# A recommendation tower's top layers: scores summed along the row on VectorE, and products moved between steps

**Profiler page.** One profiled execution on the slowest core, in us unless ns is written; L12 is line 12 of the kernel. 1 busy time (PEld: TensorE's weight loads), 2 busy tenths in 40 slices (PEclk: granted clock), 3 DMA queues, 4 the chain that ended last, 5 costly groups with the idle time before them and its releaser, 6 DMA issues.

```text
span 173.6 us, 5283 instructions
## 1 busy us (share of the span) xinstructions
PE 149.1 (86%) x2181; PEld 101.7 (59%) x2181; DVE 110.7 (64%) x255; ACT 86.6 (50%) x220; POOL 103.5 (60%) x112
## 2 busy tenths in 40 slices
PE   0398999988866889996799999979998998899995
PEld 0293545455545556645668757666965656484693
DVE  0763593998477878659287947777887459641511
ACT  2103855045786576545436747546647456822231
POOL 6778777777777777777777777777777300000000
PEclk9999999999975999999789999999999999999999
DMA  5947667484321345111111112111121100000000
GB/s 158 312 154 226 178 198 182 112 179 107 84 45 27 83 103 189 40 26 30 26 30 28 30 26 35 23 32 25 26 30 26 23 4 4 0 4 6 0 0 0
DMA packets 6965, 12.21 MB, mean 70 GB/s; under 512 B 2445, under 2 KB 2701, under 8 KB 6718
## 3 DMA queue, kind: packets, MB, share of 16 engines
q1 hardware_dynamic: 3470, 8.41, 16.3%
q0 software_dynamic: 3328, 3.41, 10.5%
q10 hardware_dynamic: 144, 0.05, 0.1%
HBM read 11.87 MB, written 0.00 MB: 68 GB/s over the span
## 4 chain that ended last, share of the span: by engine, by line
POOL 54%; PE 21%; issue 18%; DMA 3%; ACT 2%; DVE 1%; POOLq 1%; ACTq 0%; DVEq 0%
POOL emb L330 53%; PE po L433 4%; PE pv L388 2%; PE ph L495 2%; PE ph L470 2%; PE pg L405 2%; DMA emb<-table,idx 1%; PE pw L377 1%; DMA first<-starts 1%; PE po L439 1%; PE pg L420 1%; PE ph L506 1%; PE pq L357 1%; PE pw L482 1%; POOLq L91 1%
## 5 line engine op out<-in xcount | busy, mean ns | idle before, releaser
L330 POOL DMA_INDIRECT emb<-table,idx x104 | 100.2, 964 | 32.2 <-issue 31.2
L938 DVE TENSOR_REDUCE vary<-sq 128x16 f32<-128x512 f32 x32 | 20.4, 678 | 9.7 <-ACT sq L696 9.4
L377 PE MATMUL pw<-sel,emb 128*128 128x192 f32 (+4 forms) x128 | 21.6, 312 | 1.4 <-DVE emb L930 1.3
L357 PE MATMUL pq<-g,embt 128*128 128x128 f32 x104 | 17.0, 308 | 5.8 <-ACT embt L679 5.7
L696 ACT ACTIVATE sq<-pv 128x512 f32<-128x512 f32 x32 | 17.3, 592 | 9.4 <-PE pv L388 9.3
L918 DVE TENSOR_TENSOR prod<-pq,emb 128x384 f32<-128x384 f32 (+1 forms) x16 | 9.5, 591 | 18.9 <-PE pq L357 18.9
L377 PEld LDWEIGHTS pw<-sel,emb 128*128 128x128 f32 x128 | 19.1, 190 | 4.0 <-DVE emb L930 2.9
L948 DVE TENSOR_TENSOR tt<-pv,invy 128x512 f32<-128x512 f32 x32 | 20.6, 687 | 0.6
L388 PE MATMUL pv<-wt,wvf 64*128 64x512 f32 x64 | 20.9, 686 | 0.0
L357 PEld LDWEIGHTS pq<-g,embt 128*128 128x128 f32 x104 | 14.7, 212 | 9.5 <-ACT embt L679 7.5
L405 PEld LDWEIGHTS pg<-tt 128*32 128x32 f32 x1024 | 11.2, 109 | 13.1 <-issue 12.7
(11 more groups left out here) (148 smaller groups left out, 204.3 us busy)
## 6 DMA issues: line engine op xcount, KB each, us to landing
wl<-wlt SPq DMA_DIRECT2D x8, 256.0 KB, 3.0
emb<-table,idx POOLq DMA_INDIRECT x104, 2.5
mw<-wlt SPq DMA_DIRECT2D x4, 256.0 KB
wb<-wlt SPq DMA_DIRECT2D x3, 256.0 KB, 3.6
w1s<-w SPq DMA_DIRECT2D x3, 256.0 KB, 2.7
b_sb<-pack_b SPq DMA_DIRECT2D x1, 648.5 KB, 7.4
dts<-denset SPq DMA_DIRECT2D x1, 512.0 KB, 6.1
w1s<-w SPq DMA_DIRECT2D x1, 512.0 KB, 8.0
```

Source lines behind the costliest of these rows:

```text
L330: pool.indirect_dma_start(emb[:, k, :], None, table, bass.IndirectOffsetOnAxis(ap=idx[:, k:k + 1], axis=0)).then_inc(gathered[u], 16)
L357: mm = pe.matmul(pq[:, c * P:(c + 1) * P], embt[u % 2][:, c * P:(c + 1) * P], g2[:, :], start=True, stop=True)
L377: mm = pe.matmul(pw[(t * UPT + mm_) % 2][:, (lo - UR * mm_) * PR:(hi - UR * mm_) * PR], lhs, sel[:, c, lo - b0:hi - b0, :].rearrange("p j ...
L938: dve.tensor_reduce(vary[u % 2][:, s * UR:(s + 1) * UR], sq[:, s, :].rearrange("p (b q) -> p b q", q=PR), AX.X, ALU.add).then_inc(vary_rea ...
```

**Timings so far.**

- median of three runs: 176.19 us (175.63 to 176.22)
- the profiled execution: 175.74 us
- its span in the trace: 173.6 us
- PE busy: 149.1 us (86%)
- DVE busy: 110.7 us (64%)
- POOL busy: 103.5 us (60%)
- ACT busy: 86.6 us (50%)
- indirect gathers, L330: x104, 100.2 us, mean 964 ns
- chain that ended last, by engine: POOL 54%; PE 21%; issue 18%; DMA 3%; ACT 2%; DVE 1%

**Computes.**

```python
e = jnp.stack([tbl_0[ids[:, 0]], ..., tbl_25[ids[:, 25]]], axis=1)      # 512 x 26 x 64
x = layer_norm(r_dense_t @ Wd.T, gd, bd)                                # 512 x 128
y = layer_norm(jnp.einsum('bnd,ed->bne', e, Ws), gs, bs)
y = jnp.einsum('bne,pn->bep', y, Wsi)
y = jnp.swapaxes(layer_norm(y, gsi, bsi), 1, 2)                         # 512 x 32 x 128
T = jnp.concatenate([x[:, None, :], y], axis=1)
Z = jnp.einsum('bnd,bmd->bnm', T, T)
z = layer_norm(Z[:, TRIL_I, TRIL_J] @ Wl.T, gl, bl)                     # flat product; 384 of 512 kept
h = jnp.concatenate([z, r_dense_t], axis=1)
h = jnp.maximum(h @ W_top1 + b_top1, 0.0)                               # first top layer, 512 wide
h = jnp.maximum(h @ W_top2 + b_top2, 0.0)                               # second top layer, 256 wide
y = h @ W_top3                                                          # the score, 512 x 1
```

**Change tried.** The second top layer's product is turned: the stationary operand is now the activations h1 and the moving one the weights, so that rows of the batch lie on partitions. Its bias, repeated over the partitions, is put into PSUM by ScalarE ahead of the product. One VectorE operation then takes the maximum with zero, multiplies by the repeated last weights and sums along the row to one column of scores per tile. The third top layer's products are gone; one transpose at the end turns the four columns into four rows, which one copy and one store send out. On PE, the flat products, first and second top layer of the tiles 0 and 1 stand up to one step sooner, and so do the ScalarE and VectorE pieces that follow them. Tile 2's second layer stands in one piece ahead of tile 3's transposes, and one of its first-layer blocks changes place with a shuffle. The dense part of tile 3's first layer is copied to PSUM by ScalarE where it was a product with the identity. One memset moves from GpSimd to VectorE, another from within the gathers to before them, and two wide VectorE operations of the setup are cut by chunk.

```diff
         ostd = sb("ostd", [P, 1])
         oinv = sb("oinv", [P, 1])
-        yrow = wl[0:1, 6, :]
+        rep = wl[:, 6, :]
+        ycol = sb("ycol", [P, NT])
+        yrow = wl[0:NT, 7, 0:TILE]
         zs = [dts[:, i, :].rearrange("p (g b) -> p g b", b=TILE) for i in range(2)]
         xn = sq[:, 0, :].rearrange("p (t e) -> p t e", e=E)
         h1p = wl[:, 1, :].rearrange("p (o b) -> p o b", b=TILE)
         h1 = wl[:, 2, :].rearrange("p (o b) -> p o b", b=TILE)
-        h2 = wl[:, 3, 0:H2].rearrange("p (o b) -> p o b", b=TILE)
+        h2 = wl[:, 3, 0:H2]
         zn = wl[:, 4, 0:USED]
...
 
             if t == NT - 1:
-                return (pq[:, 0:P], pw[0][:, 0:P], pw[1][:, 0:P], pv[:, 0, 0:P])[o]
+                return (pq[:, 2 * P:3 * P], pw[0][:, 0:P], pw[1][:, 0:P], pv[:, 0, 0:P])[o]
             return ph[:, o * P:(o + 1) * P]
 
-        def h2_sums(t, o):
-
-            if t == NT - 1:
-                return (ph[:, 0:P], po[:, 0:P])[o]
-            return ph[:, o * P:(o + 1) * P]
+        def h2_sums():
+
+            return ph[:, 0:H2]
 
...
             sp.dma_start(w2s[:, :, :], w2).then_inc(ld_w2, 16)
 
-            sp.wait_ge(y_ready, NT)
-            sp.dma_start(out, yrow[:, :]).then_inc(stored, 16)
+            sp.wait_ge(y_copied, 1)
+            sp.dma_start(out.rearrange("o (t b) -> (o t) b", b=TILE), yrow[:, :]).then_inc(stored, 16)
             sp.wait_ge(stored, 16)
...
             pool.memset(zx[:, :], 0.0).then_inc(cleared, 1)
             pool.wait_ge(cleared, 1)
+            pool.memset(zx[96:97, :], 1.0).then_inc(cleared, 1)
+            pool.wait_ge(cleared, 2)
             pool.memset(mx[:, :, :], 0.0).then_inc(cleared, 1)
-            pool.wait_ge(cleared, 2)
-            pool.memset(tt[:, :, PR + 1], 1.0).then_inc(cleared, 1)
             pool.wait_ge(cleared, 3)
...
                                             bass.IndirectOffsetOnAxis(ap=idx[:, k:k + 1], axis=0)
                                             ).then_inc(gathered[u], 16)
-                if u == 0:
-                    pool.memset(zx[96:97, :], 1.0).then_inc(cleared, 1)
 
...
                 pe.wait_ge(zn_ready, NT + c)
                 pe.transpose(zt_last(c), zn[:, c * P:(c + 1) * P], pa("ident")).then_inc(znt_done, 1)
-
-            def top1_dense():
-                t = NT - 1
-                pe.wait_ge(prod_ready, NU)
-                pe.wait_ge(wt_ready, NU)
-                pe.wait_ge(t_ready, 2 * NU)
-                for o in range(KH):
-                    pe.matmul(h1_sums(t, o), pa("ident"), dsum[:, o, t * TILE:(t + 1) * TILE], start=True, stop=False,
-                              skip_group_check=True)
 
...
                 for c in range(KD):
                     mm = pe.matmul(h1_sums(t, o), w1s[:, c, o * P:(o + 1) * P], znt[:, c, :],
-                                   start=(c == 0), stop=(c == KD - 1), skip_group_check=True)
+                                   start=(c == 0 and o == 0), stop=(c == KD - 1), skip_group_check=True)
                 mm.then_inc(h1_done, 1)
 
             def top1_last(c):
 
                 t = NT - 1
+                if c == 0:
+                    pe.wait_ge(dense_put, KH)
                 if c < KD - 1:
...
 
                 pe.wait_ge(h1_ready, t + 1 if t < NT - 1 else t + c + 1)
+                if c == 0:
+                    pe.wait_ge(b2_put, t + 1)
                 if t == 0 and c == 0:
                     pe.wait_ge(ld_w2, 16)
-                if t == NT - 1 and c == 0:
-                    pe.wait_ge(y_ready, t)
-                for o in range(H2 // P):
-                    mm = pe.matmul(h2_sums(t, o), w2s[:, c, o * P:(o + 1) * P], h1[:, c, :],
-                                   start=(c == 0 and (o == 0 or t == NT - 1)), stop=(c == KH - 1),
-                                   skip_group_check=True)
-                    if c == KH - 1 and (t == NT - 1 or o == H2 // P - 1):
-                        mm.then_inc(h2_done, 1)
-
-            def top3(t):
-                pe.wait_ge(h2_ready, t + 1)
-                for c in range(H2 // P):
-                    if t == NT - 1 and c:
-                        pe.wait_ge(h2_half, 1)
-                    mm = pe.matmul(ph[0:1, 0:P], pb("w3")[:, c:c + 1], h2[:, c, :],
-                                   start=(c == 0), stop=(c == H2 // P - 1))
-                mm.then_inc(y_done, 1)
+                mm = pe.matmul(h2_sums(), h1[:, c, :], w2s[:, c, :], start=False, stop=(c == KH - 1),
+                               skip_group_check=True)
+                if c == KH - 1:
+                    mm.then_inc(h2_done, 1)
+
+            def turn_scores():
+
+                pe.wait_ge(y_ready, NT)
+                pe.transpose(po[0:NT, 0:P], ycol[:, :], pa("ident")).then_inc(y_turned, 1)
+
+            def last_weights():
+
+                pe.wait_ge(setup_a, AS["wx"])
+                for i, (col, n) in enumerate((("b2", H2 // P), ("w3", H2 // P))):
+                    for o in range(n):
+                        mm = pe.matmul(ph[:, i * H2 + o * P:i * H2 + (o + 1) * P],
+                                       pb(col)[:, o:o + 1].broadcast_to([P, P]), pa("ident"),
+                                       start=(i == 0 and o == 0), stop=True, skip_group_check=True)
+                mm.then_inc(setup_pe, 1)
 
...
                 if i == 1:
                     zx_weights(3)
+                if i == 3:
+                    last_weights()
                 if 0 <= i + 1 < NU:
                     contract(i + 1)
                 if i == -1:
                     x_sums()
                     expand(0)
-                if 0 <= t and k == 1:
-                    flat_linear(t, 2)
-                if 0 < t and k == 2:
+                if 0 < t < NT - 1 and k == 0:
+                    top2(t - 1, 0)
+                    top2(t - 1, 1)
                     top2(t - 1, 2)
                     top2(t - 1, 3)
+                if 0 <= t and k == 1:
+                    flat_linear(t, 3 if inner else 2)
                 if inner and k == 2:
                     shuffle(i - 1)
                     z_transposes(t)
                 if inner and k == 3:
-                    top1(t, 0)
+                    top1(t, 2)
                 if i == NU - 1:
...
                 if i == NU:
                     top1(NT - 2, 2)
-                    top1(NT - 2, 3)
                 if 0 <= i - 1 < NU and not (inner and k == 2):
                     shuffle(i - 1)
-                if 0 <= t and k == 1:
+                if i == NU:
+                    top1(NT - 2, 3)
+                if t == NT - 2 and k == 1:
                     flat_linear(t, 3)
+                if inner and k == 2:
+                    top1(t, 0)
                 if inner and k == 3:
-                    top1(t, 1)
+                    top1(t, 3)
                 if 0 <= i + 2 < NU:
...
                     flat_linear(t, 0)
                     flat_linear(t, 1)
-                if 0 < t < NT - 1 and k == 0:
-                    top2(t - 1, 0)
-                    top2(t - 1, 1)
+                if inner and k == 0:
+                    flat_linear(t, 2)
                 if inner and k == 1:
                     flat_linear(t, 4)
-                if 0 < t and k == 2:
-                    top3(t - 1)
-                if inner and k == 3:
-                    top1(t, 2)
-                    top1(t, 3)
+                if inner and k == 2:
+                    top1(t, 1)
                 if i == NU - 1:
                     top1(NT - 2, 0)
                     top1(NT - 2, 1)
             flat_linear(NT - 1, 2)
             flat_linear(NT - 1, 3)
             flat_linear(NT - 1, 4)
-            top1_dense()
             top2(NT - 2, 0)
             top2(NT - 2, 1)
+            top2(NT - 2, 2)
+            top2(NT - 2, 3)
             z_transpose_last(0)
             z_transpose_last(1)
             z_transpose_last(2)
-            top2(NT - 2, 2)
-            top2(NT - 2, 3)
             top1_last(0)
             top1_last(1)
-            top3(NT - 2)
             top1_last(2)
             top2(NT - 1, 0)
             top2(NT - 1, 1)
             top2(NT - 1, 2)
             top2(NT - 1, 3)
-            top3(NT - 1)
+            turn_scores()
 
...
                 act.activation(h1[:, o, :], h1_sums(t, o), ACT.Relu).then_inc(h1_ready, 1)
 
-            def relu2(t):
-                act.wait_ge(h2_done, t + 1)
-                for o in range(H2 // P):
-                    last = act.activation(h2[:, o, :], ph[:, o * P:(o + 1) * P], ACT.Relu,
-                                          bias=pb("b2")[:, o:o + 1])
-                last.then_inc(h2_ready, 1)
-
-            def relu2_last():
-                act.wait_ge(h2_done, NT)
-                act.activation(h2[:, 0, :], h2_sums(NT - 1, 0), ACT.Relu, bias=pb("b2")[:, 0:1]).then_inc(h2_ready, 1)
+            def put_b2(t):
+                if t == 0:
+                    act.wait_ge(setup_a, AS["rep"])
+                else:
```

(101 more changed lines are left out.)

**Estimate beforehand.** Gathers on GpSimd were taken to bind up to about 130 us, then PE and its exchanges with ACT and VectorE. Terms 0.1 + 1.4 + 0.3 + 1.42 + 0.15 = 3.4 us took 176.2 to 172.8 us, range 170.9 to 175.0.

**After the run.** New time over old: 1.0319, so slower.

The changed kernel takes 182.12 us in the median (181.3 to 185.21) against 176.2 us before; the ratio is 1.0319, with a 95% interval of 1.0253 to 1.0384. It is slower by 3%, where 172.8 us was forecast. The profiled execution, 185.21 us, is a slow one (more than 1.5% above the fastest of its kernel), so its lengths are read step by step and not as a sum, and the medians, ranges and differences from here on leave such executions out, by which the change took 182.09 us (181.3 to 182.45).

What follows compares the result with a forecast made beforehand.

Steps and rivals of the forecast that it cites:

- work before the last gathers is hidden unless PE becomes late: Up to about 130 us: GpSimd's gathers bind, with 54% of the span, so earlier PE work is hidden.
- 0.1 us for all that happens before the last gathers: At 130.51 us: tile 1's whole second layer, 1.78 us, precedes the transposes, only 0.71 us of waiting absorbs it; gain 0.1.
- The way to a slower time that was named: Steps of tiles 0 and 1: ReLU and bias copy delay expands, PE some 4 us late, 177.0 us; slower 0.05.
- 1.4 for tile 1's second layer, its score product and the wait between: At 145.49 and 147.78 us: 0.89 and 0.60 us and the ReLU wait go; of about 2.4 us, 1.4 counted.
- 0.3 for the shuffle: Behind the gathers: putting the shuffle between two first-layer blocks saves about 0.3 us.
- 1.42 for tile 2's second layer and score product: At 164.70 and 167.38 us: 0.89 and 0.53 us go whole; PE's idle stretch before the transposes takes the layer.
- 0.15 for the last score: At the end: one fused VectorE operation and one transpose replace ReLU, product and copy, saving about 0.15 us.
- The memset between the gathers: On GpSimd: removing it is worth at most 0.52 us, only where PE still waits for a gather.

**Why the prediction was wrong.**

**The main cause.** The kernel became 3% slower because two of the moved pieces make TensorE wait inside the steps that should keep up with the gathers. In the third step of tiles 0 and 1, the first block of the first top layer was put ahead of the unit's quadratic product, and waits there for VectorE's affine, the scaling and shifting behind the layer norm. In the fourth step, ScalarE's ReLU and bias copy were put ahead of its bias writes, and the next expansion waits for these. With only these two orders undone the kernel took 174.47 us in place of 182.1 us; undone singly they gave 4.3 and 4.2 us, so they are two separate costs that about add.

**That work before the last gathers is hidden unless PE becomes late: right as a rule, wrongly applied.** I read the share of GpSimd in the chain (54%) as room and counted 0.1 us for all that happens before the last gathers. But PE was 86% busy, and waited only 0.71 us for the gathers of the last unit but one. In the profiles, the third and fourth steps grew from 6.9 to 8.3 us up to 10.4 to 10.7 us, and the transposes of that unit began at 144.20 us in place of 130.51 us. With all of these pieces back in their old places the kernel took 172.17 us, so moving them cost 9.9 us where 0.1 us of gain was counted before the last gathers. This is the step that failed: I summed what PE would do and did not follow, for each moved piece, what it would wait for in its new place and what stood behind it.

**The way to a slower time that was named, ReLU and bias copy holding back the expansions: a true mechanism, half of the cause, and given too little weight.** I priced it at 177.0 us, by a lateness of 4 us, and gave slower a chance of 0.05. The wait was there, 1.66 us at 137.62 us, in a chain that goes to VectorE and ScalarE and back: first layer on PE, sum on VectorE, ReLU and copy on ScalarE, bias write, expansion on PE.

**What was not seen at all: the first-layer block in front of the quadratic product.** The product's operand was there at 124.32 us, the block's at 125.18 us, and PE takes them in program order, so both waited, and with the product everything that hangs on it. The Trainium skill, in "TensorE: Matmul & The Clock Gate", section "Step-by-step: what each phase is for", says that the matmuls stay in program order and only weight loads are pulled ahead; the trace agrees, since the product began at 126.67 us, behind the block. Putting the block back behind the product removed the wait and gave 4.3 us.

**What was also not priced: the clock.** Behind each of the two waits the granted clock went to its lower level, 0.50 of full (1.2 GHz in place of 2.4), for about 3 us, and PE took longer for the delayed work (2.25 us for eight matmuls that took 1.31 us before). With the waits filled by products that nobody reads, the clock stayed at 1.00 there and the kernel took 177.55 us in place of 182.1 us. The step with the first-layer block took 7.6 us without its wait, 8.9 us with it at the full clock and 10.4 us in the change, so wait and clock cost about the same. The Trainium skill, in the same page "TensorE: Matmul & The Clock Gate", section "What's actually happening", says that the engine runs at one of these two rates and that its activity decides which; the traces agree with both levels, and in this pair of kernels with the effect of activity, by 0.50 between 139 and 142 us and 1.00 where the waits were filled.

**The tail: right, and one term too large.** The sum for the tail was 3.3 us (1.4 for tile 1's second layer, its score product and the wait between, 0.3 for the shuffle, 1.42 for tile 2's second layer and score product, 0.15 for the last score). From the last unit's transposes to the end the span shrank from 34.5 to 31.6 us, by 2.9 us. Along the chains of waits the four terms measured 1.1, 0.4, 1.4 and 0.1 us, in the order named: only the first was too large. With all moved pieces of tiles 0 and 1 back in their old places and everything else of the change kept, the kernel took 172.17 us. That this is close to the 172.8 us forecast for the whole is in part luck: half of tile 1's second layer is in the tail again there, the tail gained 2.5 us and not 3.3, and 0.8 us came from transposes that began sooner.

**The memset between the gathers: not shown.** It was priced at 0.52 us at the most. With it, the last gather was issued at 135.42 us; without it, between 134.00 and 135.91 us in the six profiles of changed kernels. So its worth is lost in the spread of executions.

**What stays open.** Between the kernel with the two orders undone (174.47 us) and the one with all pieces of tiles 0 and 1 in their old places (172.17 us) lie 2.3 us. They may belong to the other moved pieces or to the start of the first units, which was at 18.4 us in the profiled execution of the first and at 16.1 us in that of the second, with the same setup; no run tells these apart.

**What to carry to other kernels.**

When a piece is put sooner into an engine's program, ask for each such place when its operand is ready and which ready work then stands behind it; a piece that waits costs its wait to everything behind it. A resource that holds most of the chain leaves room only as long as the next one keeps up with it: compare the length of the step with the time in which its data arrive, not the busy shares. And price a new wait of PE with the clock behind it: here about as much again as the wait, in the executions where the clock fell.

**What the runs showed of the hardware that was not expected.**

The clock fell behind waits of 1.55 and 1.66 us, each among shorter ones: PE was busy 5.61 of 8 us before one fall and 6.82 of 8 us before the other. Yet in the profile of the kernel with only the ScalarE order undone, the first of the two waits stood unchanged (3.1 us in two places) and the granted clock was 1.00 from 84 to 104 us, with PE busy 1.00, 0.98 and 1.34 us of the first three windows of 2 us. So the same wait was followed by the lower clock in one kernel and not in the other. And with the first-layer block back behind the quadratic product, and its wait gone, the clock was still 0.67 between 120 and 124 us; the kernel before had 0.57 between 84 and 88 us. So these two waits are not the only thing that the clock follows, and why is not settled. Extra work for PE, two products of 512 columns at each of four places, made the kernel 4.5 us faster (177.55 us, from 177.25 to 179.5, in place of 182.1 us).
